# Gate bias on ScalarE, V through two banks, x1 turned beside V and moved with it, four output parts that add x1 on leaving PSUM

**Trace summary.** The page is one execution under the profiler, slowest core; times in us unless marked ns, Lnnn a source line. Parts: engine busy times, 40 slices in busy tenths (PEclk is TensorE's granted clock), DMA queues, the critical chain, the costliest instruction groups (busy, mean ns, idle before and its releaser), DMA issues.

```text
span 81.4 us, 2779 instructions
## 1 busy us (share of the span) xinstructions
PE 73.8 (91%) x989; PEld 63.5 (78%) x989; DVE 55.6 (68%) x269; ACT 48.5 (60%) x194; POOL 37.3 (46%) x92
## 2 busy tenths in 40 slices
PE   6998997699999999999999999999888979999920
PEld 6897996698988888888888888888666859778810
DVE  0365678388879898888788888978845988423130
ACT  4256566397776877877877888777742224550210
POOL 6902465426446554654555466456510298720000
PEclk9999999999999999999999999999999999999998
DMA  0579500111521431251161111111122300465565
GB/s 7 160 213 306 148 6 0 36 40 32 165 58 39 108 94 48 73 135 44 48 168 49 42 55 32 35 54 44 32 62 60 55 0 8 141 210 172 157 206 160
DMA packets 11583, 7.12 MB, mean 88 GB/s; under 512 B 1185, under 2 KB 10658, under 8 KB 11570
## 3 DMA queue, kind: packets, MB, share of 16 engines
q1 hardware_dynamic: 11330, 6.76, 29.2%
q0 software_dynamic: 96, 0.07, 0.6%
q10 hardware_dynamic: 144, 0.13, 0.5%
HBM read 2.76 MB, written 2.10 MB: 60 GB/s over the span
## 4 chain that ended last, share of the span: by engine, by line
PE 77%; DMA 4%; SPq 4%; DVE 4%; ACT 3%; issue 2%; DVEq 0%
PE bank L570 19%; PE bank L556 10%; PE bank L695 10%; PE bank L594 9%; PE bank L583 9%; PE bank L682 6%; DMA x_nat<-in_x_dram 4%; PE bank L549 4%; PE bank L674 4%; PE bank L535 3%; PE bank L561 2%; ACT q_all L312 2%; DVE gz L411 1%; DVE bank L416 1%; ACT hT L306 1%
## 5 line engine op out<-in xcount | busy, mean ns | idle before, releaser
L570 PE MATMUL bank<-hT,WhT 128*128 128x64 f32 x124 | 24.4, 278 | 0.2
L261 POOL TENSOR_TENSOR x1T<-zT,hT 128x128 f32<-128x128 f32 x31 | 14.2, 459 | 22.4 <-ACT hT L306 22.4
L570 PEld LDWEIGHTS bank<-hT,WhT 128*128 128x128 f32 x124 | 18.6, 190 | 4.0 <-ACT hT L306 2.4
L411 DVE SCALAR_TENSOR_TENSOR gz<-bank,zT 128x64 f32<-128x64 f32 x64 | 14.3, 224 | 7.4 <-ACT bank L301 5.4
L306 ACT ACTIVATE hT<-bank 128x64 f32<-128x64 f32 x64 | 14.4, 225 | 7.1 <-DVE bank L416 4.8
L301 ACT ACTIVATE bank<-bank 128x64 f32<-128x64 f32 x64 | 13.7, 214 | 6.6 <-PE bank L570 4.4
L312 ACT ACTIVATE q_all<-bank,qk_sb 128x128 f32<-128x128 f32 x32 | 15.1, 478 | 1.2 <-PE bank L583 1.2
L416 DVE TENSOR_TENSOR bank<-leak_h,gz 128x64 f32<-128x64 f32 x64 | 14.8, 231 | 1.1
L406 DVE TENSOR_TENSOR leak_h<-hT,leak_tile 128x64 f32<-128x64 f32 x62 | 14.9, 240 | 0.0
L256 POOL COPY x_by_group<-x1T 128x128 f32<-128x128 f32 x32 | 13.4, 418 | 2.9 <-DVE x1T L470 0.9
L556 PE MATMUL bank<-zT,WzT 128*128 128x128 f32 x64 | 14.3, 305 | 0.0
(11 more groups left out here) (92 smaller groups left out, 79.4 us busy)
## 6 DMA issues: line engine op xcount, KB each, us to landing
v_rows<-v_nat SPq DMA_DIRECT2D x32, 64.0 KB
x_nat<-in_x_dram SPq DMA_DIRECT2D x7, 256.0 KB, 3.2
out_dram<-x_nat SPq DMA_DIRECT2D x7, 256.0 KB, 2.5
x_nat<-in_x_dram SPq DMA_DIRECT2D x2, 128.0 KB, 2.8
out_dram<-x_nat SPq DMA_DIRECT2D x2, 128.0 KB, 2.4
W_sb<-in_L_cond_W_dram ACTq DMA_DIRECT2D x1, 128.0 KB, 2.9
wv_sb<-in_L_cond_Wv_dram SPq DMA_DIRECT2D x1, 128.0 KB, 2.9
wq_sb<-in_L_cond_Wq_dram SPq DMA_DIRECT2D x2, 64.0 KB, 3.0
```

The costliest lines, as they stand in the source:

```text
L261: pool.tensor_tensor(x1T[:, t, :], zT[:, t, :], hT[:, t, :], ALU.add).then_inc(x1_ready, 1)
L411: dve.scalar_tensor_tensor(out=half(gz, c), in0=ps_th[c], scalar=1.0, in1=half(zT[:, t, :], c), op0=ALU.add, op1=ALU.mult).then_inc(gz_rea ...
L570: pe.matmul(of_step(ps_u[c], t), WhT[:, :], half(last, c), start=False, stop=True, skip_group_check=True).then_inc(u_ready[c], 1)
```

**Old kernel.**

- time, median of 3 (lowest, highest): 83.25 us (82.91, 83.64)
- profiled execution, its own time / its span: 83.18 us / 81.4 us
- granted TensorE clock, mean: 0.996
- busy: PE, PEld, DVE, ACT, POOL: 73.8, 63.5, 55.6, 48.5, 37.3 us
- DVE operation from PSUM, 128x129 (L421, mean) / 128x256 (L493): 0.29 us / 0.42 us

**Computes.**

```python
# x [B=128, T=32, D=128], cond [128, 128]
h = cond                                      # gated scan over the 32 steps
for t in range(T):
    gate = sigmoid(h @ Wh.T + x[:, t] @ Wz.T + b)
    h = tanh(h * (1 - alpha_leak) + gate * x[:, t]);  hs[:, t] = h
x1 = x + hs
# differential attention, cond (the same row for all steps) beside x1
X  = concat([broadcast(cond), x1], axis=-1)
A2 = softmax((x1 @ Wq2 + bq2) @ (x1 @ Wk2 + bk2).T / sqrt(D))
A1 = softmax((cond @ Wq1 + bq1) @ (cond @ Wk1 + bk1).T / sqrt(D))
out = x1 + (A2 - alpha * A1) @ (X @ Wv + bv)
```

**Change tried.** ScalarE's tanh takes half the bias as its own bias, and the bf16 bias matmuls and the splitting of the bias go. V's matmul and a transpose of x1 fill one bank together (257 columns), in two banks by turns; VectorE moves both out in one operation, and one DMA per step moves 1,024 bytes per row in place of 512. The transposes and V's matmuls take other places in each step's order. Parts 4, 5, 6 and 8 have no `residual`: VectorE adds x1 from the moved rows. The warming matmul ahead of V shrinks to 16 columns, and those ahead of the last Q go. Two loads of x move to ScalarE's queue, the turning of x for steps 4 and 5 goes behind step 1's second `gate_of_h`, WhT and condT are copied by VectorE, and the softmax of A1 is spread over more steps.

```diff
-    OUT_BY_ACT = (0, 1, 2, 3, 5, 7)
+    OUT_BY_ACT = (0, 1, 2, 3, 7)
-    WARM_X, WARM_W, WARM_GATE, WARM_SETUP, WARM_STEP, WARM_TAIL = 24, 4, 4, 4, 1, 3
+    WARM_X, WARM_GATE, WARM_SETUP, WARM_EARLY, SMALL = 24, 2, 4, 6, 16
-    ps_v = bank[5][:, 0:D + 1]
+    ps_vx = [bank[n][:, 0:2 * D + 1] for n in (5, 4, 2)]     # even t, odd t, last t
# gate
-    act.activation(ps_th[c], of_step(ps_u[c], t), ACT.Tanh, scale=0.5)
+    act.activation(ps_th[c], of_step(ps_u[c], t), ACT.Tanh, bias=half_b, scale=0.5)
# gate_of_x
-    pe.matmul(ps_u[c], b_parts[:, :], ones3[:, :], start=False, stop=False, skip_group_check=True)
# keep_v, and its DMA
-    dve.tensor_tensor(v_nat[:, t, 0:D + 1], ps_v_of.get(t, ps_v), cv[:, :], ALU.add)
+    dve.tensor_tensor(vx_nat[:, t, 0:2 * D + 1], vx_place(t), cv[:, :], ALU.add)
-    sp.dma_start(v_rows[t:P:T, :, :], v_nat[:, t, 0:D])
+    sp.dma_start(vx_rows[t:P:T, :, :], vx_nat[:, t, 1:2 * D + 1])
# TensorE, each step t of the scan
     gate_of_h(t, 0)
     if t % PAIR == 0:
         gate_of_x(t, 1)
-    elif t + PAIR + 1 < T:
+    elif 3 <= t < T - PAIR - 1:
         turn_x(t + PAIR + 1)
+    if t % PAIR == 1 and t > V_LAG:
+        project_v(t - V_LAG)
+    if t % PAIR == 0 and t > V_LAG:
+        turn_x1(t - V_LAG)
     gate_of_h(t, 1)
     if t % PAIR == 1 and t + 1 < T:
         gate_of_x(t + 1, 0)
     if t % PAIR == 0 and t >= Q_LAG + 1:
         project_q(t - Q_LAG, PAIR, ps_q)
-    if t >= V_LAG:
-        project_v(t - V_LAG)
+        turn_x1(t - V_LAG + 1)
+    if t % PAIR == 1 and t >= V_LAG:
+        project_v(t - V_LAG + 1)
# TensorE, behind the scan (Q of steps T-3 and T-2 now in bank 1: no wait for an earlier Q)
-    project_v(T - 3); project_q(T - 3, PAIR, ps_q); project_v(T - 2)
-    pe.wait_ge(th_ready[CH - 1], T)
-    keep_warm(WARM_TAIL, bank[2], BANK)
-    pe.wait_ge(th_ready[0], T)
-    project_q(T - 1, 1, ps_q_last); project_v(T - 1)
+    turn_x1(T - 3); project_q(T - 3, PAIR, ps_q_late); turn_x1(T - 2); project_v(T - 2)
+    project_q(T - 1, 1, ps_q_last); project_v(T - 1); turn_x1(T - 1)
# keep_out on VectorE
-    dve.tensor_copy(*out_part(n))
+    dve.tensor_tensor(dst, ps, vx_rows[:, g:g + count, D:2 * D], ALU.add)
# output parts on TensorE
-    outputs(0); outputs(1)
+    outputs(0); outputs(1); outputs(2); outputs(3)
     for n in range(4, 8):
         pe.wait_ge(dif_ready, n - 3)
-        residual(n); outputs(n - 2)
-    pe.wait_ge(o_ready[0], 1); residual(8)
-    outputs(6); outputs(7); outputs(8)
+        if n in OUT_BY_ACT: residual(n)
+        outputs(n)
+    pe.wait_ge(o_ready[0], 1); outputs(8)
```

More of the change, by code:

```diff
@@ L87, in build_gated_scan_then_diff_attention @@
         qk_sb = sb("qk_sb", [D, D + 3])
-        wv_sb = sb("wv_sb", [D, 2 * D + 1])
+        wv_sb = sb("wv_sb", [D, 2 * (D + 1)])
         wq1_sb = sb("wq1_sb", [D, D])
         wk1_sb = sb("wk1_sb", [D, D])
-        cols = sb("cols", [D, 5])
-        leak_col, leak2_col, bq1_col, bk1_col, alpha_col = (cols[:, n:n + 1] for n in range(5))
+        cols = sb("cols", [D, 7])
+        leak_col, leak2_col, bq1_col, bk1_col, alpha_col, b_col, half_b = (cols[:, n:n + 1] for n in range(7))
         bq2_col, bk2_col = wqkT[:, BQ:BQ + 1], wqkT[:, BK:BK + 1]
-        b_row = sb("b_row", [1, D])
-        b_rest = sb("b_rest", [1, 2, D])
-        b_parts = sb("b_parts", [3 * QUAD, D], bf16)
         bv_tile = sb("bv_tile", [B, D])
-        cv = sb("cv", [B, D + 1])
+        cv = sb("cv", [B, 2 * D + 1])
         x_nat = sb("x_nat", [B, T, D])
@@ L140, in build_gated_scan_then_diff_attention @@
         ps_w = [bank[n][:, 0:D] for n in (3, 4, 5)]
-        ps_a1 = bank[4]
-        ps_q_first, ps_q_last = bank[4][:, 0:B], bank[1][:, 0:B]
-        ps_v_of = {T - 3: bank[4][:, 0:D + 1], T - 2: bank[0][:, 0:D + 1], T - 1: bank[7][:, 0:D + 1]}
+        ps_a1 = bank[5][:, 3 * B:4 * B]
+        ps_q_first, ps_q_late, ps_q_last = bank[4][:, 3 * B:4 * B], bank[1][:, 0:PAIR * B], bank[3][:, 0:B]
         ps_s = [bank[n] for n in (6, 7, 1, 2)]
@@ L150, in build_gated_scan_then_diff_attention @@
         ld_x = [sem(f"ld_x{n}") for n in range(len(X_LOADS))]
[L151 to L155, removed]
+        ident_made, order_made, scale_made, b_halved, leak_made, ld_leak = (
+            sem(n) for n in ("ident_made", "order_made", "scale_made", "b_halved", "leak_made", "ld_leak"))
+        w_turned, wz_ready, wh_ready, c_turned, condT_ready = (
+            sem(n) for n in ("w_turned", "wz_ready", "wh_ready", "c_turned", "condT_ready"))
+        cv_zeroed, cv_done, cv_ready = sem("cv_zeroed"), sem("cv_done"), sem("cv_ready")
         wqk_turned, wqk_ready, bk_made, qk_done, qk_ready, row_ready = (
@@ L189, in by_place, with vx_place @@
             return ps.rearrange("p (i g) -> p i g", i=GI)
+        def vx_place(t):
+            return ps_vx[2] if t == T - 1 else ps_vx[t % 2]
         def over_keys(tile, c):
@@ L290, in _ @@
             act.preload_act_table(ACT.Tanh)
+            for n in (1, 2):
+                t, steps = X_LOADS[n]
+                act.dma_start(x_nat[:, t:t + steps, :], x[:, t:t + steps, :]).then_inc(ld_x[n], DMA)
             def z_copy(t):
@@ L300, in gate @@
                 act.wait_ge(u_ready[c], t + 1)
-                act.activation(ps_th[c], of_step(ps_u[c], t), ACT.Tanh, scale=0.5).then_inc(th_ready[c], 1)
+                act.activation(ps_th[c], of_step(ps_u[c], t), ACT.Tanh, bias=half_b, scale=0.5
+                               ).then_inc(th_ready[c], 1)
             def state(t, c):
@@ L310, in keep_q @@
                 act.wait_ge(q_done, t + 1)
-                ps = ps_q_first if t == 0 else ps_q_last if t == T - 1 else ps_q[:, (t - 1) % PAIR * B:][:, 0:B]
+                pair = ps_q_late if t >= T - 3 else ps_q
+                ps = ps_q_last if t == T - 1 else pair[:, (t - 1) % PAIR * B:][:, 0:B]
                 act.activation(of_batches(q_all, t), by_place(ps), ACT.Identity, bias=qk_sb[:, M_BIAS:M_BIAS + 1]
@@ L317, in _ @@
             act.wait_ge(w_turned, 1)
[L318 to L322, removed]
+            act.activation(WzT[:, :], ps_w[0], ACT.Copy).then_inc(wz_ready, 1)
+            act.wait_ge(b_halved, 1)
             for t in range(T):
@@ L340, in _ @@
                     act.activation(wqkT[:, 0:2 * D], ps_wqk, ACT.Copy).then_inc(wqk_ready, 1)
-                if t == 4:
-                    keep_q(0)
                 if t % PAIR == 1 and t >= Q_LAG + 2:
                     keep_q(t - Q_LAG)
[L345 to L349, removed]
+                if t == A1_STEP + 6:
                     act.wait_ge(a1_step, 2)
-                    act.activation(a1_e[:, :], a1_d[:, :], ACT.Exp, scale=SCALE).then_inc(a1_exp, 1)
+                    act.activation(a1_e[:, :], a1_x[:, :], ACT.Exp, bias=a1_st[:, 0:1], accum_out=a1_st[:, 1:2]
+                                   ).then_inc(a1_exp, 1)
                 state(t, 1)
@@ L395, in _ @@
             dve.tensor_copy(leak_tile[:, :], leak2_col.broadcast_to([D, BC])).then_inc(leak_made, 1)
+            dve.wait_ge(w_turned, 2)
+            dve.tensor_copy(WhT[:, :], ps_w[1]).then_inc(wh_ready, 1)
+            dve.wait_ge(c_turned, 1)
+            dve.tensor_copy(condT[:, :], ps_w[2]).then_inc(condT_ready, 1)
             dve.wait_ge(leak_made, 2)
@@ L433, in _ @@
                     leak(t + 1, 0)
+                if t == V_LAG:
+                    dve.wait_ge(cv_ready, 1)
+                    dve.wait_ge(cv_zeroed, 1)
+                    dve.wait_ge(row_ready, 2)
+                if t == V_LAG + 1:
+                    dve.wait_ge(q_done, 1)
+                    dve.tensor_scalar(of_batches(q_all, 0), by_place(ps_q_first), qk_sb[:, M_BIAS:M_BIAS + 1], None,
+                                      ALU.add).then_inc(q_first_kept, 1)
+                if t == A1_STEP + 1:
+                    dve.wait_ge(ld_a1, 5 * DMA)
+                    dve.wait_ge(a1_proj, 1)
+                    dve.tensor_scalar(a1_q[:, :], ps_a1, bq1_col, None, ALU.add).then_inc(a1_q_ready, 1)
+                if t == A1_STEP + 3:
+                    dve.wait_ge(a1_proj, 2)
+                    dve.wait_ge(a1_q_ready, 1)
+                    dve.scalar_tensor_tensor(out=a1_prod[:, :], in0=ps_a1, scalar=bk1_col,
+                                             in1=a1_q[:, :], op0=ALU.add, op1=ALU.mult).then_inc(a1_prod_ready, 1)
+                if t == A1_STEP + 5:
+                    dve.wait_ge(a1_logits, 1)
+                    dve.tensor_reduce(a1_st[:, 0:1], ps_a1[:, 0:T], AX.X, ALU.max, negate=True).then_inc(a1_step, 1)
+                    dve.tensor_copy(a1_x[:, :], ps_a1[:, 0:T]).then_inc(a1_step, 1)
                 if t >= V_LAG:
-                    if t == V_LAG:
-                        dve.wait_ge(cv_ready, 1)
-                        dve.wait_ge(row_ready, 2)
                     keep_v(t - V_LAG)
@@ L473, in _ @@
             dve.wait_ge(v_kept, T)
-            dve.transpose(row_term[:, :], v_nat[:, :, D]).then_inc(row_ready, 1)
```

(109 more changed lines are left out.)

87 lines of the change are left out of this document (23 added, 64 removed).

**After the run.** The changed kernel takes 114.42 us (median of four; 113.6 to 118.04) against 83.37 us before: 1.37 times the time before, with a 95% interval of 1.357 to 1.383. The prediction was 79.8 us, with a range of 78.2 to 81.9 us.

The account below looks back on a forecast made before the run. The prediction took TensorE to bound the kernel, with 77% of the chain of waits. Its terms summed as 83.25 - 1.8 - 1.0 - 0.9 + 0.3 = 79.8 us, with a range of 78.2 to 81.9 us.

Parts of the forecast that it names:

- 0.3 us for the last stores: Output stage: time taken back from the 2.1 us gain for the landing of the stores, leaving 1.8 us.
- 0.9 us of gain, 0.3 of loss and 2.8 of gain: Forecast for the start (0.9 gained), the scan's 14 pairs (0.3 lost) and the end (1.0 and 1.8 gained).
- 0.02 us more a pair of steps: Scan: added TensorE work of 0.14 us a pair mostly fills waits; over 14 pairs 0.3 us lost.
- ring: Scan: the ring of tanh and VectorE operations beside TensorE's work, said to be almost as long as that work.
- V's eviction: Scan: VectorE's eviction grows from 0.29 to about 0.42 us, mostly fitting gaps ahead of the next gate.
- The start: Start: x loaded early, its turning moved back and the bias no longer split gain 0.9 us.
- 1.0 forecast: Behind the scan: no warming matmuls ahead of the last Q, no bank wait; scores start about 1.0 us earlier.
- 1.8 forecast: Output stage: fourteen transposes leave TensorE's chain, 2.1 us, less 0.3 us for the stores' landing: 1.8 us gained.
- The strongest way to slower: Scan: V's eviction and work between gate halves delay 30 steps by 0.15 us, 4.5 us; slower by over 1%: 0.05.

**Why the prediction was wrong.**

**The step that failed: the main cause was not in the sum.** The prediction forecast 79.8 us from terms for TensorE and VectorE, and had none for the DMA that moves V, and now x1, into row order in each step. The only DMA cost in it was 0.3 us for the last stores. The change doubles that move from 64 to 128 KB, and its destination is four partitions, the places of one step. With all loads of x issued ahead of the moves, 32 such moves took 76.0 us, 2.38 us each, while the scan's steps took 1.93 us on average. So the moves fall behind, and in the changed kernel the attention waits 12 us for the last of them. This is shown from both sides: the kernel before with that doubled move alone takes 115.1 us (83.2 without it), and the changed kernel with the same 128 KB written to all 128 partitions takes 92.3 us, or 92.7 us written to eight. Of the 31 us that the change costs, 22.1 are this. With V alone moved, 64 KB to four partitions as before the change, the kernel takes 92.2 us: there a move takes 0.94 us, well within a step. The trace before gave a hint that went unused: its DMA share was 0.15 to 0.18 in stretches without loads of x (42 to 50 GB/s), 60 to 70% of a quarter of the 16 engines, where the kernel before with the doubled moves stands at 0.26 to 0.27 with nothing else running.

That share is about a quarter, and the packet records show 4.0 packets of a move in flight on average in the changed kernel, most often eight with moves to eight partitions, and about 16 at the height of a move to 128. The page DMA: Bandwidth & Descriptors of the Trainium skill, section Why a DMA increments its semaphore by 16 and not by 1, says that a DMA runs on the largest number of engines up to 16 that divides the slowest dimension of both sides; by that rule it is four for four partitions, eight for eight and 16 for 128. The counts in flight agree with it. The count of engines alone does not give 2.38 us: a packet also lasted 76 ns on average in place of 47 with moves to 128 partitions, and why is open.

**What looks like other trouble follows from the moves.** The loads of x stand in the same queue and reach TensorE late (waits up to 3.0 us), and the granted clock then falls to 0.50, which is 1.2 GHz. But with all loads of x issued first the kernel still takes 111.6 us: the scan ends 8 us earlier and the wait for the moves grows from 12 to 17 us. A wait that ends on x was not worth its length.

**What is left without that cause** is 9.1 us over the kernel before (92.3 against 83.2 us, with the moves spread over 128 partitions). In the two profiled executions the first state comes 3.1 us later (10.13 against 7.08 us), the scan from there to the last state takes 7.4 us longer, and what follows is 1.2 us shorter, though it holds a stop of TensorE of 2.0 us (the last point of this document). The prediction had 0.9 us of gain, 0.3 of loss and 2.8 of gain there.

**The scan: 0.02 us more a pair of steps was forecast, 0.44 us was measured** (3.60 against 3.16 us late in the scan, in the kernel with spread moves; from step 8 to 16, where the softmax of A1 runs too, a pair grew by 0.53). The larger part is the warming matmul ahead of each V, which shrank from 128 to 16 columns and had no term in the sum. With it V takes 0.44 us of TensorE's queue; a 128-column one and V took 0.34 us before, and V without any takes 0.22. Taking it away brought the pair to 3.30 us and the kernel to 89.5 us. The other 0.14 us a pair was not tested; the gate's tanh takes 0.29 us with a bias against 0.21 without, twice a pair in each half's ring, which is that size and which the prediction did not count at all. V's eviction, forecast at 0.42 us and measured at 0.42 in place of 0.29, and the transposes are candidates as well.

**The start: 0.9 us of gain was forecast, 2.6 us of loss came.** The first `gate_of_h` matmul starts at 8.46 us in place of 5.88:

```profile
6.75 0.15 DVE L371 TENSOR_SCALAR cols<-cols 128x1 f32<-128x1 f32 x1 [6.75 <-DMA cols<-in_L_cond_b_dram]
...
7.54 0.15 DVE L373 TENSOR_SCALAR cols<-cols 128x1 f32<-128x1 f32 x1 [0.63 <-DMA cols<-in_L_cond_alpha_dram]
...
8.46 0.66 PE L556 MATMUL bank<-condT,WhT 128*128 128x64 f32 x2 [2.91 <-DVE condT L379]
```

The bias was split on VectorE before, and is now loaded as a column of 128 single values, behind two loads of x that had been moved ahead on ScalarE's queue; it landed 5.1 us after its issue, and VectorE, which now also copies WhT and condT, waits for it and for the leak in program order. Before, the row form had landed by 3.35 us. The column form is not the whole of it: the leak, a column in both kernels, landed within 3.0 us of its issue before and 5.4 us after it now (2.12 to 7.54), which points at the loads ahead of both. This reading is from the traces alone; no run put the loads back.

**The end of the scan and the output stage came near the forecast**, where the moves did not hold them up. From the last state to the first score 1.80 us pass in place of 2.64 (0.84 us gained, 1.0 forecast), and from the first score to the end 17.5 us in place of 19.7 (2.2 gained, 1.8 forecast), both in the changed kernel with V alone moved.

**The strongest way to slower** in the prediction was a ring delayed by 0.15 us a step, which would end at 84 us. It named the right stage (0.22 us a step were measured late in the scan) with a reason that the runs do not bear out: it put the delay on V's longer eviction and on the work between the two halves' gate matmuls. Moving V out of there gave 0.06 us a pair; the eviction was not tested by itself. Its time of 84 us was short because it, too, left the moves out, and took the start for a gain.

**What to carry to other kernels.**

Price a DMA by the partitions it writes, not by its bytes and the total rate: where a move in every step goes to few partitions, compare its time, per DMA engine that it can use, with the step before it is made larger. A DMA share that stays near a quarter of the 16 engines for a long stretch, as here, can be a queue of such moves that has fallen behind, whatever the first wait in the list is. And a smaller matmul need not be a cheaper one: the 16-column matmul took more of TensorE's queue than the 128-column one that it replaced.

**What the runs showed of the hardware.**

- A move of 128 KB in rows of 1,024 bytes from 128 to four partitions takes 2.38 us in a queue of them, about 55 GB/s, at a DMA share of 0.26 to 0.29. To eight partitions it takes 1.05 us, to 128 partitions 0.52, and both keep up with steps of 1.8 us. A move of 64 KB in rows of 512 bytes to four partitions takes 0.94 us. The times other than 2.38 are medians from the first packet of a move to the end of its last.
- A packet of 1,024 bytes lasts 76 ns on average in moves to four partitions (changed kernel), 61 ns to eight and 47 ns to 128.
- A bf16 matmul of 16 columns between 128*128 ones costs TensorE's queue about 0.2 us (V's slot 0.44 us with it, 0.22 without), more than a 128-column one (0.34 - 0.22, about 0.1 us).
- ScalarE's tanh on 128x64 from PSUM took 0.288 us with a bias column and 0.214 without.
- In the kernels that move 128 KB a step to 128 or eight partitions TensorE stands still for 1.1 to 2.2 us in the scores (with 128 partitions in the second chunk's, or in the third's without the 16-column matmuls; with eight partitions 2.0 us in the fourth's), with no releaser in the profile; in the other kernels no such stop is longer than 0.6 us. It ends 1.3 to 1.6 us behind a packet of 16 KB on the queue that the profile calls instruction, so late code is a candidate; it was not tested. Here it is in the kernel with 128 partitions.

```profile
75.17 0.33 PE L693 MATMUL bank<-x_by_group,q_all 128*32 128x32 f32 x14 [1.99 <-issue]
```
